# A residual restarted from centred rows and norm roots on ScalarE, in a four-layer linear-attention tower

**Trace summary.** One profiled execution on the slowest core, in us unless ns is written; L12 is line 12 of the kernel. 1 busy time (PEld: TensorE's weight loads), 2 busy tenths in 40 slices (PEclk: granted clock), 3 DMA queues, 4 the chain that ended last, 5 costly groups with the idle time before them and its releaser, 6 DMA issues.

```text
span 127.8 us, 2349 instructions; the slowest of 8 cores (127.1 to 127.8 us)
## 1 busy us (share of the span) xinstructions
PE 117.4 (92%) x771; PEld 83.7 (66%) x771; DVE 85.3 (67%) x353; ACT 73.8 (58%) x157; POOL 35.0 (27%) x63
## 2 busy tenths in 40 slices
PE   5999999789999999979999899989998999999992
PEld 1573849457666677847787587758676768657662
DVE  6665696979881386876767865776597584562560
ACT  5413599868999925555445262538045525968620
POOL 7947600390039108230400331040304040000000
PEclk9999999999999999999999999999999999999999
DMA  4799999810000000000000000000000000000001
GB/s 66 159 304 248 317 322 322 269 45 0 0 3 5 0 0 0 3 5 0 0 0 0 0 0 5 0 0 0 3 0 5 0 0 0 0 5 3 0 0 41
DMA packets 2368, 6.80 MB, mean 53 GB/s; under 512 B 658, under 2 KB 1202, under 8 KB 1844
## 3 DMA queue, kind: packets, MB, share of 16 engines
q1 hardware_dynamic: 2210, 6.58, 17.6%
q10 hardware_dynamic: 146, 0.07, 0.2%
HBM read 6.52 MB, written 0.13 MB: 52 GB/s over the span
## 4 chain that ended last, share of the span: by engine, by line
PE 67%; DVE 18%; ACT 6%; issue 4%; POOL 3%; ACTq 0%; DVEq 0%
PE PS L1248 11%; PE PS L1260 11%; DVE mom L751 4%; PE PS L1448 4%; PE PS L1117 4%; PE PS L1071 4%; PE PS L1441 3%; POOL rt L461 3%; PE PS L1090 2%; DVE Xn L786 2%; PE PS L1381 2%; DVE Cen L766 2%; PE PS L1404 2%; DVE var L765 2%; PE PS L1432 2%
## 5 line engine op out<-in xcount | busy, mean ns | idle before, releaser
L461 POOL TENSOR_TENSOR rt<-var,power 128x2 f32<-128x2 f32 x28 | 19.1, 696 | 58.8 <-DVE var L765 44.0
L586 ACT ACTIVATE Hd<-PS,moev 128x512 f32<-128x512 f32 x32 | 20.0, 698 | 4.7 <-PE PS L1248 2.9
L937 DVE SCALAR_TENSOR_TENSOR Tmp<-PS,moev,Wb 128x256 f32<-128x256 f32 x14 | 6.8, 484 | 12.7 <-PE PS L1260 6.9
L1071 PE MATMUL PS<-warm 128*128 128x512 bf16 x43 | 13.7, 426 | 1.5 <-DVE warm L686 1.5
L1260 PE MATMUL PS<-Hd,w2m 128*64 128x256 f32 x112 | 14.3, 388 | 0.1
L751 DVE BATCH_NORM_STATS2 mom<-PS 128x6 f32<-128x128 f32 x24 | 7.1, 296 | 7.0 <-PE PS L1448 4.1
L1248 PE MATMUL PS<-SA,w1h 128*128 128x512 f32 x28 | 11.7, 416 | 0.0
L1248 PE MATMUL PS<-SA,w1l 128*128 128x512 f32 x28 | 11.1, 396 | 0.0
L1260 PEld LDWEIGHTS PS<-Hd,w2m 128*64 128x64 f32 x112 | 7.3, 136 | 5.4 <-ACT Hd L586 2.0
L514 ACT COPY XT<-PS 128x128 f32<-128x128 f32 x9 | 2.4, 267 | 11.6 <-PE PS L1117 11.6
L1117 PE MATMUL PS<-ident,Xn 128*128 128x128 f32 x20 | 6.5, 324 | 2.8 <-DVE Xn L786 2.4
(11 more groups left out here) (241 smaller groups left out, 269.7 us busy)
## 6 DMA issues: line engine op xcount, KB each, us to landing
w1r<-in_w1e SPq DMA_DIRECT2D x2, 1024.0 KB, 13.6
w2m<-in_w2e SPq DMA_DIRECT2D x2, 512.0 KB, 14.2
bd<-in_bd SPq DMA_DIRECT2D x1, 1024.0 KB, 12.2
f<-in_f SPq DMA_DIRECT2D x1, 1024.0 KB, 13.7
wa<-in_wa SPq DMA_DIRECT2D x1, 386.5 KB, 4.0
f<-in_f SPq DMA_DIRECT2D x1, 256.0 KB, 13.5
rows<-in_rows SPq DMA_DIRECT2D x1, 256.0 KB, 15.7
early<-in_early SPq DMA_DIRECT2D x1, 157.0 KB, 2.2
```

Of the source, the lines that this page charges most:

```text
L461: gp.tensor_tensor(rt[:, slot, c], var[:, slot, c], power[:, c], ALU.pow).then_inc(done[j], 1)
L586: ac.activation(Hd[:, i % HBUFS, c, :], up_bank(e, c), ACT.Gelu if m == 0 else ACT.Relu, bias=b1a[:, m, e, c:c + 1]).then_inc(up_read, 1)
L937: ve.scalar_tensor_tensor(dst, down_slot(e), b2c[:, m, e:e + 1], Wb[:, e, :], ALU.add, ALU.mult).then_inc(down_read, 1)
L1071: te.matmul(where, warm[:, 0:P], warm[:, :], start=True, stop=True)
```

**Starting point.**

| what | us |
|---|---|
| median of 3 runs | 129.28 (129.21 to 129.4) |
| the profiled execution's own time | 129.49 |
| its span in the trace, slowest core | 127.8 |
| TensorE busy in the span | 117.4 |
| VectorE busy | 85.3 |
| ScalarE busy | 73.8 |
| GpSimd busy | 35.0 |

**Computes.**

```python
def _layernorm(x, g, b):
    mu = x.mean(-1, keepdims=True)
    var = ((x - mu) ** 2).mean(-1, keepdims=True)
    return (x - mu) * jax.lax.rsqrt(var + EPS) * g + b

def _forward(x, ...):                     # DEPTH 4, EMB 64, HEADS 8, FF 256
    for i in range(DEPTH):
        h = _layernorm(x, ln1_g[i], ln1_b[i])
        x = x + _linear_attn(h, Wq[i], Wk[i], Wv[i], Wo[i], bo[i])
        h = _layernorm(x, ln2_g[i], ln2_b[i])
        x = x + (jax.nn.gelu(h @ W1[i] + b1[i], approximate=False) @ W2[i] + b2[i])
    return x

h = h + _L1_attn_ref(_layernorm(h, axis=-1), ...)   # the four layers
h = h + _L1_ffn_ref(_layernorm(h, axis=-1), ...)    # the second experts
```

**Modification.** In the layers the roots are made by ScalarE as exp(-0.5 ln(v)), in one table that also serves the attention's Exp, so Exp has no load of its own. The new sum of x starts in one fixed bank for each tile (`x_ps`) from identity times the centred rows Cen, and the bias is added by another full product. The means that this leaves out are kept in a small tile and added by a product in the last layer. Xb is left for layer 0 only. In the second norm both statistics come first and one root serves both tiles, and VectorE makes both copies of XT. The banks of the FFN's rises are no longer used twice. The fills (`keep_warm`) go from 4 to 0 ahead of the layers and from 3 (last layer 1) to 2 ahead of the restart. The fill of v_ps comes behind the keys. The diff, cut to its core:

```diff
-WARM_START, WARM_EMB, WARM_TURNS, WARM_WAVES, WARM_EXPERTS, WARM_AGAIN, WARM_LAYERS, WARM_SECOND, WARM_LAST = (
-    4, 3, 1, 5, 1, 9, 4, 3, 1)
+LOG_AND_EXP = "natural_log_exp_and_others"
+
+
+WARM_START, WARM_EMB, WARM_TURNS, WARM_WAVES, WARM_EXPERTS, WARM_AGAIN, WARM_SECOND = (
+    4, 3, 1, 5, 1, 9, 2)
...
-            second = n >= LN_L1 and (n - LN_L1) % 2
-            return PS[:, 1 - j if second else j, 0:P]
+            if n < LN_L1:
+                return PS[:, j, 0:P]
+            second = (n - LN_L1) % 2
+            return PS[:, 6 + j if second else 6 - j, 0:P]
...
-            PS[:, 2, 0:W], PS[:, 3, 0:W], PS[:, 4, 0:W], PS[:, 1, 0:P])
-        mix_ps, ksum_ps = PS[:, 2, 0:P], PS[:, 6, HC:HC + 1]
+            PS[:, 2, 0:W], PS[:, 3, 0:W], PS[:, 4, 0:W], PS[:, 7, 0:P])
+        mix_ps, ksum_ps = PS[:, 2, 0:P], PS[:, 5, P:P + 1]
 
         def ekr_ps(j):
-            return PS[:, (5, 7)[j], 0:P]
+            return PS[:, 6 - j, 0:P]
 
         def qt_ps(j):
-            return PS[:, (4, 6)[j], 0:P]
-
-        def att_ps(j):
-            return PS[:, (0, 3)[j], 0:P]
-
-        def fup_ps(j, c):
-            first = (2, 4, 0, 2)[HC * j + c]
-            return PS[:, first:first + NS, 0:P]
-
-        def fdown_ps(j):
-            return PS[:, 6 + j, 0:P]
+            return PS[:, 4 - j, 0:P]
+
+        def fup_ps(c, js):
+
+            first = 4 if c else (2, 6)[js[0]]
+            return PS[:, first:first + NS, (js[0] if c else 0) * P:(js[-1] + 1 if c else 1) * P]
+
+        def x_ps(j):
+
+            return PS[:, j, 0:P]
...
-            reciprocal_root(1, guarded2, 2, root2)
-            reciprocal_root(0, guarded, 4, root)
             pool.wait_ge(u_ready, 1)
             gp.tensor_tensor(cols(Xb[:, :]), cols(U[:, :]), row(rows1[:, 0, 0, :], NG), ALU.add).then_inc(xb_ready, 1)
-            for n in range(5, 5 + 2 * LAYERS):
-                reciprocal_root(0, guarded, n, root)
...
+            def root_of(n, js, again=False):
+
+                g = slice(NS * js[0], NS * (js[-1] + 1))
+                for j in js:
+                    act.wait_ge(moments[j], measured(n) + 1)
+                slot = 1 if again else 0
+                ac.activation(logv[:, slot, g], mom[:, g, 2], ACT.Ln, scale=(1 + EPS if again else 1) / D,
+                              bias=tiny[:, slot:slot + 1]).then_inc(log_ready, 1)
+                logs.append(n)
+                act.wait_ge(log_ready, len(logs))
+                ins = ac.activation(rt[:, slot, g], logv[:, slot, g], ACT.Exp, scale=-0.5)
+                ins.then_inc((root2 if again else root)[js[0]], 1)
+
+            logs = []
...
+            ac.preload_act_table_set(LOG_AND_EXP)
+            keep(LN_L1, back_ps, h_kept, root_first=True, again=True)
             act.wait_ge(l1_in, L1_DMAS * 16)
+            RISES = 3
             for l in range(LAYERS):
+                if l:
+                    for j in range(NJ):
+                        root_of(ln_first(l), [j])
                 turned_out(ln_first(l))
+                if l == 0:
+                    root_of(LN_L1, [0, 1])
...
+                root_of(ln_second(l), [0, 1])
                 ac.preload_act_table(ACT.Gelu)
-                turned_out(ln_second(l))
                 act.wait_ge(ff_b1_ready, l + 1)
                 for j in range(NJ):
                     for c in range(HC):
-                        act.wait_ge(fup_made, (l * NJ + j) * HC + c + 1)
-                        ac.activation(Hd[:, j, c, 0:W].rearrange("p (s t) -> p s t", s=NS), fup_ps(j, c), ACT.Gelu,
+                        act.wait_ge(fup_made, RISES * l + ((1, 2), (3, 2))[j][c])
+                        ac.activation(Hd[:, j, c, 0:W].rearrange("p (s t) -> p s t", s=NS), fup_ps(c, [j]), ACT.Gelu,
                                       bias=lvecs[:, l, 4 + c:5 + c]).then_inc(fup_read, 1)
-                if l < LAYERS - 1:
-                    ac.preload_act_table(ACT.Exp)
-            keep(("moe", 1), fdown_ps, [h1_ready] * NJ)
+                ac.preload_act_table_set(LOG_AND_EXP)
+            keep(("moe", 1), x_ps, [h1_ready] * NJ, root_first=True)
             turned_h_out(1)
             operand_out(1)
+            ac.preload_act_table(ACT.Tanh)
...
+                if by_scalar(n):
+
+                    slot, both = 0 if again is None else 1, together or (n == LN_L1 and again is None)
+                    made = (root if again is None else root2)[0 if both else j]
+                    dve.wait_ge(made, again or roots_at(n, 0 if both else j))
+                    r = rt[:, slot, NS * j:NS * (j + 1)]
+                    ve.tensor_tensor(cols(tile(dst, j)), cols(tile(Cen, j)), wide(r, NS), ALU.mult).then_inc(done, 1)
+                    return
...
-                    measure(n, [fdown_ps(j) for j in range(NJ)], EPS, fdown_made, l, between=residual(fdown_ps, l, 0))
+                    measure(n, [x_ps(j) for j in range(NJ)], EPS, fdown_made, l)
                     norm(n, 0, Xn, normed[0])
-                    residual(fdown_ps, l, 0)(1)
                     norm(n, 1, Xn, normed[1])
+                    step(ve.tensor_tensor(means[:, :], means[:, :], mom[:, :, 1], ALU.add))
                     turned_out(n)
...
-                measure(n, [att_ps(j) for j in range(NJ)], EPS, att_made, l + 1)
+                measure(n, [x_ps(j) for j in range(NJ)], EPS, att_made, l + 1, together=True)
                 dve.wait_ge(ff_b1_made, l + 1)
                 ve.tensor_tensor(lvecs[:, l, 4:4 + HC], ff_b1_ps, lvecs[:, l, 4:4 + HC],
                                  ALU.add).then_inc(ff_b1_ready, 1)
-                norm(n, 0, Xn, normed[0])
-                for j in range(NJ):
-                    residual(att_ps, l, 1)(j)
-                norm(n, 1, Xn, normed[1])
+                for j in range(NJ):
+                    norm(n, j, Xn, normed[j], together=True)
+                dve.wait_ge(xt_made[0], n + 1)
+                ve.tensor_copy(tile(XT, 0), turned(0, n)).then_inc(xt_read[0], 1)
                 turned_out(n)
+                if l == 0:
+                    step(ve.tensor_copy(means[:, :], mom[:, :, 1]))
+                elif l < LAYERS - 1:
+                    step(ve.tensor_tensor(means[:, :], means[:, :], mom[:, :, 1], ALU.add))
+                else:
+                    ve.tensor_tensor(means[:, :], means[:, :], mom[:, :, 1], ALU.add).then_inc(means_ready, 1)
+                step.settle()
                 for e in range(l * E // LAYERS, (l + 1) * E // LAYERS):
                     split_weights(e)
-            measure(("moe", 1), [fdown_ps(j) for j in range(NJ)], EPS, fdown_made, LAYERS)
+            measure(("moe", 1), [x_ps(j) for j in range(NJ)], EPS, fdown_made, LAYERS)
...
+            def restart(n, j):
+
+                pe.wait_ge(centred[j], measured(n) + 1)
+                te.matmul(x_ps(j), ident[:, :], tile(Cen, j), start=True, stop=False)
+
+            def bias_row(l, which, j):
+
+                te.matmul(x_ps(j), ident[:, :], row(rows1[:, l, which, :], NS), start=False, stop=False)
...
+                te.matmul(k_ps, bd1[:, l, 1, :], both(ln1_b[:, l, :]), start=True, stop=False)
                 if l == 0:
-                    keep_warm(WARM_LAYERS, PS[:, 3, :])
-
-                te.matmul(k_ps, bd1[:, l, 1, :], both(ln1_b[:, l, :]), start=True, stop=False)
+                    turn_tile(n, 0)
                 te.matmul(q_ps, ln1_b[:, l, :], both(bd1[:, l, 0, :]), start=True, stop=False)
-                if l == 0:
-                    for j in range(NJ):
-                        pe.wait_ge(h_kept[j], 1)
-                turn_tile(n, 0)
-                te.matmul(v_ps, ln1_b[:, l, :], both(bd1[:, l, 2, :]), start=True, stop=False)
+                if l:
+                    turn_tile(n, 0)
                 turn_tile(n, 1)
                 pe.wait_ge(bd1_g_ready, l + 1)
...
                 rows_of(q_ps, 0, 1).then_inc(q_made, 1)
+                if l == 0:
+                    for j in range(NJ):
+                        pe.wait_ge(h_kept[j], 1)
+                te.matmul(v_ps, ln1_b[:, l, :], both(bd1[:, l, 2, :]), start=True, stop=False)
                 for j in range(NJ):
                     ins = rows_of(v_ps, 2, j)
                 ins.then_inc(v_made, 1)
 
-                pe.wait_ge(xb_ready, 1 + 2 * NJ * l)
-                te.matmul(att_ps(0), ident[:, :], tile(Xb, 0), start=True, stop=False)
+                if l:
+                    restart(n, 0)
+                    bias_row(l, 0, 0)
                 for j in range(NJ):
                     pe.wait_ge(ek_ready[j], l + 1)
                     te.transpose(ekr_ps(j), tile(Ek, j), ident[:, :]).then_inc(ekr_made[j], 1)
 
                 pe.wait_ge(qe_ready, l + 1)
-                te.matmul(att_ps(1), ident[:, :], tile(Xb, 1), start=True, stop=False)
+                if l:
+                    restart(n, 1)
+                    bias_row(l, 0, 1)
+                else:
+                    pe.wait_ge(xb_ready, 1)
```

(119 more changed lines are left out.)

**Estimate beforehand.** A chain of short steps passed between engines, not any engine's work, was taken to bound the four layers. Entry 0.85 us plus three layers 1.45 us gave 2.3 us off 129.28, so 127.0 us, range 125.9 to 128.6.

**Outcome.** The kernel needs nearly the same time, 0.28% less.

The changed kernel takes 129.08 us (median of 17 runs, 128.6 to 129.18) against 129.46 us before (17 runs), a ratio of 0.9972 with a 95% interval of 0.9964 to 0.998: 0.36 us of 129.46, where 2.3 us were forecast. The profiled execution has a span of 127.2 us on its slowest core; the granted clock is 1.0 on all eight cores, so the clock did not fall.

A forecast was written before the change was run, and what follows sets the result against it.

The forecast's parts named there:

- Entry to layer 0: Before layer 0: ScalarE's roots replace four GpSimd roots in a row (2.69 us); keys some 0.8 us sooner, 0.85 us with the residual.
- the residual's leaving the chain: At the entry to layer 0: the residual no longer waits for U and another 0.74 us sum; part of the entry's 0.85 us.
- Second norm and FFN: From second norm's statistics to those of x (5.37 us): no bank wait, no separate second root; x's statistics about 0.9 us sooner.
- First norm: Next layer's first norm: roots need the 1.28 us table load after the last Gelu, so 76.39 moves only to about 75.7.
- Behind the keys: After the first norm: fill of v and two more products delay turning Ek; about 0.5 us a layer left, three layers 1.45 us.
- The last FFN: Last layer's FFN: six products ahead of its transposes and the means behind them, counted as nothing.
- the Tanh load ahead of the last experts: Before the last experts: a Tanh table load just fits.
- The rival: In the layers: fewer fillers and more waits drop TensorE's clock to 1.2 GHz, ending near 131 us; chance of slower 0.07.

**Why the prediction missed.**

The forecast was 127.0 us, 2.3 us faster, with 125.9 us to 128.6 us as the range; measured were 129.08 us, 0.28% faster than before. The direction held, the size did not. By the rows of the two traces the change gained 0.60 us at the entry and 0.23 us in three layers, and lost 0.32 us in the last FFN: 0.51 us, and 0.38 us by the medians. Below, restart is the product that starts the sum of x again from the centred rows, and bias product the one that adds the bias.

**The main cause.** The change made the keys of a layer ready 0.48 us sooner, counted from the statistics of its preceding second norm (8.74 us against 9.22), and then spent 0.41 us of it behind the keys (2.82 us against 2.41 to the masked context), where the fill of v and four products, restart and bias of two tiles, stand in TensorE's queue. A layer came out at 13.60 us against 13.67. With the same four products moved to where TensorE was waiting for the root, the kernel took 127.96 us, 1.12 us less, and the stretch was back at 2.41 us, although the fill stayed where it was; the fill alone was not moved back. What the keys could gain was itself cut in half by ScalarE's table load behind the last Gelu: with Relu in place of Gelu and no loads the kernel took 127.68 us, 1.40 us less, the keys ready another 0.47 us sooner. These are two costs of similar size; with both away the kernel took 127.34 us.

**Entry to layer 0: 0.85 us forecast, 0.60 us measured.** The mechanism was right: four roots on GpSimd in a row, 2.69 us, are gone. The keys came 0.59 us sooner (statistics to the reduction over the keys 3.40 us against 3.99) rather than 0.8. The price of the root was not what missed: two small instructions, each at no more than the 0.27 us of a copy, were 0.30 us for the logarithm and 0.20 us for the exponential. But of GpSimd's four roots the keys had waited for the first two only: the first tile's norm came 0.21 us sooner (1.21 us behind the statistics against 1.42) and the second tile's some 0.45 us. The forecast's 0.8 us was too much for that. The Trainium skill, "ScalarE: Activation LUTs", section "What ACT_TABLE_LOAD costs", states 186 ns plus 0.833 ns an element for an activation with immediates and about 93 ns more for each pointer operand; the trace agrees (an estimate from the page gives 0.28 and 0.19 us for two columns), as the logarithm takes its bias from a tile and the exponential does not. And the residual's leaving the chain, forecast at 0.05 us, brought nothing of its own: keys to masked context is 2.47 us before and 2.46 after.

**Second norm and FFN: 0.9 us sooner forecast, 0.59 us measured** (5.37 to 4.78 us). What was mis-sized is the part of the shared root: the first Gelu came only 0.18 us sooner (3.10 us behind the statistics against 3.28). The first tile's norm started 1.33 us behind the statistics against 1.37, and two filler products (0.45 us) and the four of restart and bias (0.94 us) stood in TensorE's queue ahead of the transposes, so that the first copy of transposed rows started no sooner than before (2.15 us against 2.09). With the bias products left out the statistics of x came 0.10 us sooner; leaving out the fillers was not tried. The other 0.41 us came from the banks, and it was worth nothing to the layer: with the fourth rise waiting for a bank again the statistics of x came 0.41 us later, and yet the keys came 0.06 us sooner and the layer took 13.53 us against 13.60. The chain there ran from the last Gelu through the table load to the logarithm.

**First norm: "the norm at 76.39 moves to about 75.7 and no further", with about 0.5 us of the layer's gain left.** The forecast had seen that the load, hidden before, would hold the roots back. It put the norm 0.69 us sooner in a layer's time; it was 0.20 us (6.67 us behind the statistics of the second norm against 6.87), since the last Gelu ended only 0.12 us sooner (4.73 us against 4.85), the table load took 1.28 us and the logarithm followed at once. The keys wait for the second tile as well, whose root ScalarE makes behind the first one's: its norm came 0.54 us sooner (7.10 us against 7.64), close to the keys' 0.48 us. The same section of the Trainium skill gives a load of about 1283 ns, which the trace bears out, and a drain of about 1380 ns more for every switch; here the load starts 0.02 us behind the last Gelu and the next activation 0.01 us behind the load's end, so the second part did not show.

**Behind the keys.** The forecast named the right products, the fill of v and two products more than before. From a norm 0.69 us sooner it took 0.48 us a layer to be left, so it priced them at about 0.2 us. They cost 0.41 us, and the keys were 0.48 us sooner, not 0.69: 0.07 us was left. These two mis-sized terms, 1.45 us for three layers against 0.23 in the traces, are the step that failed; they are 1.22 us of the 1.79 us between the forecast and the traces.

**The last FFN, counted as nothing, lost 0.32 us.** The forecast named its products and gave no reason for the nothing. Two restart, two bias and two H products took 1.38 us of the chain ahead of the transposes and the means 0.64 us behind the rises; before, two H products stood ahead of the transposes, two Xb products of 0.58 us together between them, and no means behind. Leaving the bias products out of it gave 0.46 us back there.

**What held:** the Tanh load ahead of the last experts fitted (it ends at 106.96, the first Relu starts at 107.08, 4.50 us behind the second statistics of x; 4.51 before). The rival, a fall of TensorE's clock to 1.2 GHz with fewer filler products, did not happen: the granted clock stayed at 1.0, the level of 2.4 GHz, on every core.

Open: what ScalarE's roots alone are worth in the second norms, what the fill of v costs by its place alone, and what the two filler products (0.45 us of the chain in each second norm) cost were not tried.

**What to carry to other kernels.**

A product that only prepares a sum costs little while TensorE waits (four of them 0.07 us a layer here) and up to its full 0.22 us where the stretch is bound by TensorE's queue (two of them 0.46 us in the last FFN). So ask of each one where in the order it stands: the same four products in a waiting place made the kernel 1.12 us faster. Moving an operation to another engine moves it into that engine's order too: a root on ScalarE is cheap, but behind a Gelu it inherits the 1.28 us table load. And a milepost that comes sooner is a gain only if the chain goes through it: here the statistics of x could come 0.41 us later without the layer growing longer.

**What was not expected of the hardware.**

ScalarE's smallest activations are not alike: over two to four columns, 0.30 us for the logarithm with its bias from a tile and 0.20 us for the exponential without one, back to back with some 0.03 us between (a dependent pair 0.53 us). On GpSimd `pow` of the same two columns takes 0.70 us, but needs a VectorE instruction of 0.17 us ahead of it; from the end of the statistics to the norm that was 1.06 us for GpSimd (69.83 to 70.89) and 0.73 us for ScalarE with its table in place (69.42 to 70.15), the latter for both tiles at once.
